# Attention inner loop: score multiply moved from GpSimd to VectorE, drains switched off, a fourth probability slot, a later Wo load

## Chip, cores and metric

The kernel runs as one launch on the 8 cores of one Trainium2 chip. Every core computes one batch element of 2048 x 1024 and nothing is exchanged between cores. The metric is the device time of the slowest core, in microseconds (us).

## What is computed

One pre-norm transformer layer in the reference's words, cut to what matters:

```python
def attn(x, ...):                       # H = 16 heads, dk = 64, N = 2048
    Q, K, V = proj(x, Wq), proj(x, Wk), proj(x, Wv)
    scores = Q @ K.T / sqrt(dk) + mask  # mask: -0.25*log(i-j) below the diagonal, -inf above
    return softmax(scores) @ V @ Wo + bo

def ffn(x, ...):                        # complex linear layer, W_real/W_imag unfolded from G1, G2
    out_real = x_real @ W_real.T - x_imag @ W_imag.T + bias_real
    out_imag = x_real @ W_imag.T + x_imag @ W_real.T + bias_imag

x = x + attn(layernorm(x)); x = x + ffn(layernorm(x))
```

The additive mask is applied as a factor after the exponential: exp(score + mask) = exp(score) * decay, with decay = (i-j)^-0.25 held in the table `decayS`.

## The kernel before, in words

Instructions are collected per engine in a list (`P.emit`) and each list is run in order; between engines there are only the waits that are written out (semaphores tE, vE, aE, pE for TensorE, VectorE, ScalarE, GpSimd, and one per DMA group). The helper line L39 is the wait itself. DMAs are issued by SyncE (SP) and GpSimd (POOL), in order with what else these engines have to do.

The stages on each core:

- Layer norm and transposes of 16 row tiles, the decay table beside them, then Q and K of head pair 0 (`emit_qk_compute`, L371 and L382) and V (L459, L469).
- Eight head pairs. In each, 40 steps run over four chunks c of 512 queries; chunk c has 4c+4 key tiles mt of 128. One step k is: `emit_ST`, two score matmuls into `stP` (L567, L573; 64 rows each, side by side); `emit_exp`, one ScalarE exponential of 128 x 1024 from PSUM into a slot of `PTb` (L590); `emit_mult`, two GpSimd multiplications of 128 x 512 by the decay table, in place (L604, L609); `emit_attnV`, four matmuls that add into `pv` (L634, L642) and `pr`, the row sums (L649, L655). After the last key tile of a chunk VectorE takes the reciprocal of `pr` (L679) and multiplies `pv` by it into `attn_outT` (L682).
- Between two pairs: Q and K of the next pair, and a bound on its scores (L393 to L429).
- Output projection, second layer norm and feed-forward over 16 row tiles (`stageA` L795 to L822, `stageB`, `stageC` L874 to L893).

Two further activities run beside attention. `emit_wbuild_unit` builds the feed-forward weights `WfS`: SP loads `g1b` and `g2b` (L494, L497), GpSimd multiplies and adds them into `Wacc` (L502, L507, L509) and, after 16 and after 32 units, copies to `WfS` (L517 to L532, drain L535). Four units are emitted after each pair. `emit_qk_weights` loads Wq and Wk of the pair after next from the GpSimd queue (L347, L351). `WoS` is loaded from the GpSimd queue after pair 5 (L720).

The order within a pair is the one in the loop: step k emits its score matmuls and exponential, the multiplication of step k-1, which waits for the exponential of step k, and attnV of step k-2, which waits for the multiplication of step k-1:

```python
for k in range(S):
    emit_ST(k)
    emit_exp(k)
    if k >= 1:
        emit_mult(k - 1, er[k])
    if k >= 2:
        emit_attnV(k - 2, pgate=mrr[k - 1])
```

With `PARANOID` on, the semaphore of a step is raised by a separate drain behind the work: L580 (TensorE, behind the score matmuls), L595 (ScalarE), L615 (GpSimd) and, at a chunk's last key tile, L661 (TensorE). L696 and L699 are drains at the end of a pair that do not depend on `PARANOID`.

Of the kernel before, what the change touches and what calls it, by code (L numbers as in the profile page):

```python
# [9 lines left out]
BF16 = mybir.dt.bfloat16  # L10
# [4 lines left out]
SEQ, D, H, DK = 2048, 1024, 16, 64  # L15
NT = SEQ // 128
FT = D // 128
# [43 lines left out]


DEBUG_TAPS = False
PARANOID = True


def build_program():
# [29 lines left out]
    P = Plan()  # L97

    with ExitStack() as TOP:
        E = TOP.enter_context  # L100
# [23 lines left out]
        xnrot = E(nc.sbuf_tensor("xnrot", [128, 2 * 1024], BF16))  # L124
        sqscr = E(nc.sbuf_tensor("sqscr", [128, 1024], F32))
        stat = E(nc.sbuf_tensor("stat", [128, 96], F32))
        WoS = E(nc.sbuf_tensor("WoS", [128, FT * D], BF16))
        identS = E(nc.sbuf_tensor("identS", [128, 128], BF16))
        ones1 = E(nc.sbuf_tensor("ones1", [1, 128], BF16))
        ones64 = E(nc.sbuf_tensor("ones64", [128, 64], BF16))  # L130
# [188 lines left out]
        QTs = attnscope.enter_context(nc.sbuf_tensor("QTs", [128, 2 * SEQ], BF16))  # L319
        KTs = attnscope.enter_context(nc.sbuf_tensor("KTs", [128, 2 * SEQ], BF16))  # L320
        V = attnscope.enter_context(nc.sbuf_tensor("V", [128, NT * 1024], BF16))
        PTb = attnscope.enter_context(nc.sbuf_tensor("PTb", [128, 3 * 1024], BF16))
        Wqp = attnscope.enter_context(nc.sbuf_tensor("Wqp", [128, 2 * 1024], BF16))
        Wkp = attnscope.enter_context(nc.sbuf_tensor("Wkp", [128, 2 * 1024], BF16))
        cmS = attnscope.enter_context(nc.sbuf_tensor("cmS", [2, 16], F32))
# [115 lines left out]
        with ExitStack() as WVS:  # L441
            WvS = WVS.enter_context(nc.sbuf_tensor("WvS", [128, FT * 512], BF16))
            for half in range(2):
                lastmm_for_dma = None
                if half == 1:
                    lastmm_for_dma = (tE, tE.v)
                P.emit("gpsimd", lambda g, half=half: g.dma_start(
                    out=WvS[:, :].rearrange("p (t f) -> p t f", t=FT),
                    in_=dwv.rearrange("(t p) f -> p t f", p=128)[:, :, half * 512:(half + 1) * 512]),
                    waits=([lastmm_for_dma] if lastmm_for_dma else []), inc=dWv, k=16)  # L450
                dg_wv = dWv.v
                for mt in range(NT):
                    j, pw = pool.acquire()
                    for tin in range(FT):
                        w = []
                        if tin == 0:
                            w = [(vE, xnT_all), (dWv, dg_wv)] + pw
                        P.emit("tensor", lambda t, j=j, mt=mt, half=half, tin=tin:
                               t.matmul(stP[j][:, 0:512],  # L459
                                        ftv(xnT)[:, tin, mt * 128:(mt + 1) * 128],  # L460
                                        WvS[:, tin * 512:(tin + 1) * 512],
                                        start=(tin == 0), stop=(tin == FT - 1)),
                               waits=w, inc=(tE if tin == FT - 1 else None))
                    mmrec = tE.v
                    evw = [(tE, mmrec)]
                    if mt == 0 and half == 0:
                        evw.append((aE, ae_decay))
                    ev = P.emit("vector", lambda v, j=j, mt=mt, half=half:
                                v.tensor_copy(  # L469
                                    V[:, mt * 1024 + half * 512:mt * 1024 + (half + 1) * 512],  # L470
                                    stP[j][:, 0:512]),
                                waits=evw, inc=vE)
                    v_done = ev
                    pool.release(j, vE, ev)
            P.emit("vector", lambda v: v.drain(fusable=False), inc=vE)
            v_done = vE.v

        gscope = ExitStack()
        Wacc = gscope.enter_context(nc.sbuf_tensor("Wacc", [128, 2048], F32))
# [2 lines left out]

        wb_units = [(part, c, pt) for part in range(2) for c in range(4)
                    for pt in range(4)]
        wb_state = {"gfree": None, "idx": 0, "done": None}

        def emit_wbuild_unit():
            if wb_state["idx"] >= len(wb_units):
# [54 lines left out]
        with ExitStack() as AVS:  # L543
# [7 lines left out]
            for p in range(PAIRS):  # L551
# [30 lines left out]

                def emit_exp(k):
                    j = k % 2
                    slot = (g0 + k) % 3
                    we = [(tE, strec[k])]
                    if (g0 + k - 3) in gav:
                        we.append((tE, gav[g0 + k - 3]))
                    e_ = P.emit("scalar", lambda s, j=j, slot=slot, pi=pi:
                                s.activation(PTb[:, slot * 1024:(slot + 1) * 1024],  # L590
                                             stP[j][:, 0:1024], AF.Exp,
                                             bias=negCS[:, pi:pi + 1]),
                                waits=we, inc=aE)
                    if PARANOID:
                        e_ = P.emit("scalar", lambda s: s.drain(fusable=False), inc=aE)  # L595
                    er[k] = e_
                    stp_wait[j] = [(aE, e_)]
                    exp_by_j[j] = e_

                def emit_mult(k, gate):  # L600
                    c, mt = steps[k]
                    slot = (g0 + k) % 3
                    off = 384 + c * 512 - mt * 128
                    P.emit("gpsimd", lambda g, slot=slot, off=off: g.tensor_mul(  # L604
                        PTb[:, slot * 1024:slot * 1024 + 512],
                        PTb[:, slot * 1024:slot * 1024 + 512],
                        decayS[:, off:off + 512]),
                        waits=[(aE, gate), (aE, ae_decay)])
                    m_ = P.emit("gpsimd", lambda g, slot=slot, off=off: g.tensor_mul(  # L609
                        PTb[:, slot * 1024 + 512:(slot + 1) * 1024],  # L610
                        PTb[:, slot * 1024 + 512:(slot + 1) * 1024],
                        decayS[:, off:off + 512]),
                        inc=pE)
                    if PARANOID:
                        m_ = P.emit("gpsimd", lambda g: g.drain(fusable=False), inc=pE)  # L615
                    mrr[k] = m_

                def emit_attnV(k, pgate=None):
# [1 line left out]
                    c, mt = steps[k]  # L620
                    cpi = c % 2
                    nmt = 4 * c + 4
                    slot = (g0 + k) % 3
                    wv_ = [(pE, pgate if pgate is not None else mrr[k])]
                    if mt == 0:
                        wv_.append((vE, v_done))
                        wv_.append((vE, ve_ones))
# [68 lines left out]
                dr = P.emit("scalar", lambda s: s.drain(fusable=False), inc=aE)  # L696
                emit_mult(S - 1, dr)
                emit_attnV(S - 2, pgate=mrr[S - 1])
                pdr = P.emit("gpsimd", lambda g: g.drain(fusable=False), inc=pE)  # L699
                emit_attnV(S - 1, pgate=pdr)  # L700
                gstep = g0 + S
                pool.free_req[0] = (aE, exp_by_j[0]) if exp_by_j[0] else None
# [13 lines left out]
                            out=taps["t_negc"], in_=negCS[:, :]), inc=dG, k=16)  # L716
                for _ in range(4):
                    emit_wbuild_unit()
                if p == 5:
                    P.emit("gpsimd", lambda g: g.dma_start(  # L720
                        out=WoS[:, :].rearrange("p (t f) -> p t f", t=FT),
                        in_=dwo.rearrange("(t p) f -> p t f", p=128)),
                        inc=dWo, k=16)
                    dg_wo = dWo.v
            attn_done_t = tE.v
            P.emit("vector", lambda v: v.drain(fusable=False),
                   waits=[(vE, aev_last)], inc=vE)
# [3 lines left out]
        gscope.close()  # L731
        attnscope.close()

        boS = TOP.enter_context(nc.sbuf_tensor("boS", [1, D], F32))
        bfHi = TOP.enter_context(nc.sbuf_tensor("bfHi", [1, D], BF16))
        bfLo = TOP.enter_context(nc.sbuf_tensor("bfLo", [1, D], BF16))
        with nc.sbuf_tensor("bfS", [1, D], F32) as bfS:
            P.emit("sync", lambda s: s.dma_start(out=bfS[:, :], in_=dbf),
                   inc=dBf, k=16)
            ds_bf = dBf.v  # L740
            P.emit("vector", lambda v, bfS=bfS: v.tensor_copy(bfHi[:, :], bfS[:, :]),
                   waits=[(dBf, ds_bf), (vE, attn_done_v)], inc=vE)
# [1 line left out]
            P.emit("vector", lambda v, bfS=bfS: v.tensor_sub(  # L744
                bfLo[:, :], bfS[:, :], bfHi[:, :]), waits=[(vE, ve_bfhi)])
            ve_bflo = P.emit("vector", lambda v: v.drain(fusable=False), inc=vE)
        P.emit("sync", lambda s: s.dma_start(out=boS[:, :], in_=dbo), inc=dBo, k=16)
        ds_bo = dBo.v
        x2 = TOP.enter_context(nc.sbuf_tensor("x2", [128, NT * 1024], F32))
        outbuf = TOP.enter_context(nc.sbuf_tensor("outbuf", [128, 2 * 1024], F32))  # L750
# [270 lines left out]
```

How the kernel before makes its waits and increments, by code:

```python
        def op(e, w=w, build_fn=build_fn, inc=inc, k=k):  # L37
            for (h, val) in w:
                e.wait_ge(h, val)
            ins = build_fn(e)
            if inc is not None:
                ins.then_inc(inc.h, k)
```

## Time and profile before

| | |
|---|---|
| median of 3 runs | 2628.57 us (2616.21 to 2629.66) |
| profiled execution | 2626.3 us |
| its span, slowest core (core 3) | 2624.7 us |
| spans of the other cores | 2602.0 to 2616.4 us |
| mean granted TensorE clock | 0.598 to 0.603 |
| busy share of the span: TensorE, VectorE, ScalarE, GpSimd | 37%, 16%, 16%, 34% |
| attention with the projections between pairs | about 262 to 2263 us of the span |

The span runs from the first to the last instruction of the core; 1.6 us of the profiled time lie outside it. Times in the rows are us from the span's start. In the rows PE is TensorE, PEld its weight loads, DVE VectorE, ACT ScalarE, POOL GpSimd, SP SyncE; an engine name with a q behind it is its sequencer (waits, drains). The granted clock is a fraction of TensorE's full 2.4 GHz.

### The profile page before, as it was taken

Reading aid. Unit: us, or ns where it says so; the run is one execution under the profiler, and the core shown is the slowest. Engines: PE = TensorE matmul, PEld = TensorE weight load, DVE = VectorE, ACT = ScalarE, POOL = GpSimd, SP = SyncE. Lnnn points to the kernel's source line nnn. Section 1 sums busy time; section 2 is a strip of 40 time slices with the busy share of each in tenths; the row PEclk is TensorE's granted clock in tenths of the full one; section 3 lists DMA queues with packets and bytes.
Section 4 is the critical chain, followed back from the end, with each engine's and each line's share of the span. In section 5 each row is a group of like instructions: output and inputs, shape, how many; then the busy total and the mean of one; then the engine's idle time right before and its main releaser. Section 6 shows DMA issues by size and latency. Waiting matters only on the chain.

```text
span 2624.7 us, 14696 instructions; the slowest of 8 cores (2602.0 to 2624.7 us)
## 1 busy us (share of the span) xinstructions
PE 959.8 (37%) x3672; PEld 275.9 (11%) x3672; DVE 432.9 (16%) x523; ACT 423.8 (16%) x475; POOL 891.2 (34%) x768
## 2 busy tenths in 40 slices
PE   0158222422242224223422432242224222265656
PEld 0023000100010001000100100010001000021222
DVE  5533000110011002000100010011001100153333
ACT  0010221211121122121212112121211221000000
POOL 2210433343443434334443433343334334410000
PEclk9988555655565556555655555555556555577777
DMA  2131000100010001000100100012001000101011
GB/s 76 56 57 16 0 0 0 41 0 0 0 40 0 0 0 41 0 0 6 34 0 0 24 16 0 0 32 40 0 0 33 0 0 0 40 33 64 33 64 48
DMA packets 39397, 52.57 MB, mean 20 GB/s; under 512 B 21782, under 2 KB 23830, under 8 KB 39192
## 3 DMA queue, kind: packets, MB, share of 16 engines
q1 hardware_dynamic: 18520, 43.25, 5.1%
q0 software_dynamic: 20800, 8.39, 3.0%
q8 instruction: 37, 0.61, 0.1%
q14 instruction: 40, 0.33, 0.0%
HBM read 51.63 MB, written 8.39 MB: 23 GB/s over the span
## 4 chain that ended last, share of the span: by engine, by line
PEldq 16%; POOL 16%; POOLq 15%; PE 15%; ACT 14%; issue 9%; DVE 7%; DMA 4%; PEld 2%; DVEq 1%; ACTq 1%; SPq 0%
PEldq L580 15%; POOLq L615 14%; POOL PTb L604 14%; ACT PTb L590 13%; PE stP L371 5%; PE psF L874 3%; DMA xrot<-x 3%; PE stP L459 2%; DVE stat L218 1%; PE psW L807 1%; PEld pv L634 1%; PEld pr L655 1%; POOL sqscr L216 1%; DVE stat L232 1%; PEldq L39 1%
## 5 line engine op out<-in xcount | busy, mean ns | idle before, releaser
L604 POOL TENSOR_TENSOR PTb<-PTb,decayS 128x512 bf16<-128x512 bf16 x320 | 367.6, 1149 | 1143.8 <-ACTq L595 1102.7
L634 PE MATMUL pv<-PTb,V 128*64 128x512 bf16 x320 | 193.8, 606 | 1265.0 <-POOLq L615 1252.9
L590 ACT ACTIVATE PTb<-stP,negCS 128x1024 bf16<-128x1024 f32 x320 | 356.5, 1114 | 1456.2 <-PEq L580 1452.4
L679 DVE RECIPROCAL recipS<-pr 128x512 f32<-128x512 f32 x32 | 107.5, 3358 | 1704.0 <-PEq L661 1704.0
L609 POOL TENSOR_TENSOR PTb<-PTb,decayS 128x512 bf16<-128x512 bf16 x320 | 367.5, 1148 | 0.0
L642 PE MATMUL pv<-PTb,V 128*64 128x512 bf16 x320 | 202.7, 633 | 0.0
L649 PE MATMUL pr<-PTb,ones 128*64 128x512 bf16 x320 | 202.7, 633 | 0.0
L655 PE MATMUL pr<-PTb,ones 128*64 128x512 bf16 x320 | 202.7, 633 | 0.0
L567 PE MATMUL stP<-QTs,KTs 64*128 64x512 bf16 x320 | 191.5, 599 | 20.0 <-issue 11.2
L573 PE MATMUL stP<-QTs,KTs 64*128 64x512 bf16 x320 | 193.3, 604 | 0.0
L634 PEld LDWEIGHTS pv<-PTb,V 128*64 128x64 bf16 x320 | 41.2, 129 | 1418.4 <-issue 1418.4
L216 POOL TENSOR_TENSOR sqscr<-x 128x1024 f32<-128x1024 f32 x16 | 30.3, 1892 | 249.7 <-DVE stat L218 236.4
L874 PE MATMUL psF<-WfS,xnT 128*128 128x512 bf16 x256 | 93.4, 530 | 0.0
L240 ACT ACTIVATE stat<-stat 128x1 f32<-128x1 f32 x32 | 6.5, 203 | 440.2 <-DVEq L235 440.2
L807 PE MATMUL psW<-WoS,attn_outT 128*128 128x512 bf16 x256 | 65.6, 402 | 29.0 <-DVEq L776 27.5
L216 POOL TENSOR_TENSOR sqscr<-xrot 128x1024 f32<-128x1024 f32 x16 | 31.7, 1980 | 113.6 <-DMA xrot<-x 109.5
L296 PE MATMUL psT<-identS,xnrot 128*128 128x128 bf16 x128 | 16.2, 306 | 142.4 <-DVEq L258 142.4
L371 PE MATMUL stP<-xnT,Wqp 128*128 128x512 bf16 x256 | 66.2, 424 | 4.0 <-PEq L661 3.5
L459 PE MATMUL stP<-WvS,xnT 128*128 128x512 bf16 x256 | 60.7, 403 | 11.9 <-DMA WvS<-wv 11.7
L567 PEld LDWEIGHTS stP<-QTs,KTs 64*128 64x128 bf16 x320 | 32.0, 100 | 268.6 <-issue 268.6
L371 PE MATMUL stP<-xnT,Wkp 128*128 128x512 bf16 x256 | 58.1, 386 | 0.0
L507 POOL TENSOR_TENSOR g1b<-g1b,g2b 128x512 f32<-128x512 f32 x24 | 31.5, 1311 | 69.7 <-DMA g2b<-g2rep 68.9
(86 smaller groups left out, 923.3 us busy)
## 6 DMA issues: line engine op xcount, KB each, us to landing
xrot<-x SPq DMA_DIRECT2D x32, 512.0 KB, 4.9
g1b<-g1rep SPq DMA_DIRECT2D x32, 256.0 KB, 2.7
g2b<-g2rep SPq DMA_DIRECT2D x32, 256.0 KB, 3.1
out<-outbuf SPq DMA_DIRECT2D x8, 1024.0 KB, 4.9
Wqp<-wq POOLq DMA_DIRECT2D x8, 256.0 KB, 5.4
Wkp<-wk POOLq DMA_DIRECT2D x8, 256.0 KB, 6.8
WvS<-wv POOLq DMA_DIRECT2D x2, 1024.0 KB, 14.1
WoS<-wo POOLq DMA_DIRECT2D x1, 2048.0 KB, 18.9
```

The costliest lines, as they stand in the source:

```text
L371: t.matmul(stP[j][:, 0:512], Wt[:, pi * 1024 + tin * 128:pi * 1024 + (tin + 1) * 128], ftv(xnT)[:, tin, c * 512:(c + 1) * 512], start=(tin ...
L567: P.emit("tensor", lambda t, j=j, pi=pi, mt=mt, c=c: t.matmul(stP[j][:, 0:512], KTs[0:64, pi * SEQ + mt * 128:pi * SEQ + (mt + 1) * 128], ...
L573: P.emit("tensor", lambda t, j=j, pi=pi, mt=mt, c=c: t.matmul(stP[j][:, 512:1024], KTs[64:128, pi * SEQ + mt * 128:pi * SEQ + (mt + 1) * 128],
L580: P.emit("tensor", lambda t: t.drain(fusable=False), inc=tE)
L590: s.activation(PTb[:, slot * 1024:(slot + 1) * 1024], stP[j][:, 0:1024], AF.Exp, bias=negCS[:, pi:pi + 1]),
L604: P.emit("gpsimd", lambda g, slot=slot, off=off: g.tensor_mul(PTb[:, slot * 1024:slot * 1024 + 512], PTb[:, slot * 1024:slot * 1024 + 512] ...
L609: m_ = P.emit("gpsimd", lambda g, slot=slot, off=off: g.tensor_mul(PTb[:, slot * 1024 + 512:(slot + 1) * 1024], PTb[:, slot * 1024 + 512:( ...
L615: m_ = P.emit("gpsimd", lambda g: g.drain(fusable=False), inc=pE)
L634: t.matmul(pv[cpi][0:64, :], V[:, mt * 1024 + h0 * 64:mt * 1024 + h0 * 64 + 64], PTb[:, slot * 1024:slot * 1024 + 512], start=(mt == 0), s ...
L642: t.matmul(pv[cpi][64:128, :], V[:, mt * 1024 + h1 * 64:mt * 1024 + h1 * 64 + 64], PTb[:, slot * 1024 + 512:(slot + 1) * 1024], start=(mt ...
L649: t.matmul(pr[cpi][0:64, :], ones64[:, :], PTb[:, slot * 1024:slot * 1024 + 512], start=(mt == 0), stop=islast, tile_position=(0, 0), skip ...
L655: t.matmul(pr[cpi][64:128, :], ones64[:, :], PTb[:, slot * 1024 + 512:(slot + 1) * 1024], start=(mt == 0), stop=islast, tile_position=(0, ...
```

## The change

- `PARANOID` becomes False: the drains at L580, L595, L615 and L661 are not emitted, and the matmul, exponential or multiplication in front raises the semaphore itself.
- `emit_mult` issues its two multiplications on VectorE instead of GpSimd, and attnV waits for vE instead of pE. The drain at the end of a pair (L699) becomes VectorE's.
- `PTb` has four slots instead of three, so the exponential waits for the attnV of four steps back instead of three.
- `WoS` is no longer held during attention: it is allocated after it, in memory that attention used, and its load waits for the last attention matmul. The small loads of bias rows (`bfS`, `boS`) wait for that too.
- The first load of `emit_wbuild_unit` waits for the last V matmul.

The weight-build units stay where they were in the GpSimd list; with the multiplications gone that list holds, during attention, only these units and the loads of `emit_qk_weights`.

```diff
-PARANOID = True
+PARANOID = False
...
-        PTb = attnscope.enter_context(nc.sbuf_tensor("PTb", [128, 3 * 1024], BF16))
+        PTb = attnscope.enter_context(nc.sbuf_tensor("PTb", [128, 4 * 1024], BF16))
...
+            v_mm_done = tE.v
...
-        wb_state = {"gfree": None, "idx": 0, "done": None}
+        wb_state = {"gfree": (tE, v_mm_done), "idx": 0, "done": None}
...
-                    slot = (g0 + k) % 3
+                    slot = (g0 + k) % 4
                     we = [(tE, strec[k])]
-                    if (g0 + k - 3) in gav:
-                        we.append((tE, gav[g0 + k - 3]))
+                    if (g0 + k - 4) in gav:
+                        we.append((tE, gav[g0 + k - 4]))
...
-                    P.emit("gpsimd", lambda g, slot=slot, off=off: g.tensor_mul(
+                    P.emit("vector", lambda v, slot=slot, off=off: v.tensor_mul(
                         PTb[:, slot * 1024:slot * 1024 + 512],
                         PTb[:, slot * 1024:slot * 1024 + 512],
                         decayS[:, off:off + 512]),
                         waits=[(aE, gate), (aE, ae_decay)])
-                    m_ = P.emit("gpsimd", lambda g, slot=slot, off=off: g.tensor_mul(
+                    m_ = P.emit("vector", lambda v, slot=slot, off=off: v.tensor_mul(
                         PTb[:, slot * 1024 + 512:(slot + 1) * 1024],
                         PTb[:, slot * 1024 + 512:(slot + 1) * 1024],
                         decayS[:, off:off + 512]),
-                        inc=pE)
-                    if PARANOID:
-                        m_ = P.emit("gpsimd", lambda g: g.drain(fusable=False), inc=pE)
+                        inc=vE)
...
-                    wv_ = [(pE, pgate if pgate is not None else mrr[k])]
+                    wv_ = [(vE, pgate if pgate is not None else mrr[k])]
...
-                pdr = P.emit("gpsimd", lambda g: g.drain(fusable=False), inc=pE)
+                pdr = P.emit("vector", lambda v: v.drain(fusable=False), inc=vE)
...
-                if p == 5:
-                    P.emit("gpsimd", lambda g: g.dma_start(
-                        out=WoS[:, :].rearrange("p (t f) -> p t f", t=FT),
-                        in_=dwo.rearrange("(t p) f -> p t f", p=128)),
-                        inc=dWo, k=16)
-                    dg_wo = dWo.v
...
+        WoS = TOP.enter_context(nc.sbuf_tensor("WoS", [128, FT * D], BF16))
+        P.emit("gpsimd", lambda g: g.dma_start(
+            out=WoS[:, :].rearrange("p (t f) -> p t f", t=FT),
+            in_=dwo.rearrange("(t p) f -> p t f", p=128)),
+            waits=[(tE, attn_done_t)], inc=dWo, k=16)
+        dg_wo = dWo.v
...
-        P.emit("sync", lambda s: s.dma_start(out=boS[:, :], in_=dbo), inc=dBo, k=16)
+        P.emit("sync", lambda s: s.dma_start(out=boS[:, :], in_=dbo),
+               waits=[(tE, attn_done_t)], inc=dBo, k=16)
```

## Rows read from the trace of the kernel before

**Rows 1.** The page's chain that ended last, shares by line

```profile
PEldq L580 15%; POOLq L615 14%; POOL PTb L604 14%; ACT PTb L590 13%; PE stP L371 5%; PE psF L874 3%; DMA xrot<-x 3%; PE stP L459 2%; DVE stat L218 1%; PE psW L807 1%; PEld pv L634 1%; PEld pr L655 1%; POOL sqscr L216 1%; DVE stat L232 1%; PEldq L39 1%
```

**Rows 2.** The chain in order of time, one step: start, length, what

```profile
1052.23 1.40 PEldq L580
...
1053.76 1.11 ACT PTb L590
...
1055.11 1.15 POOL PTb L604
1056.26 1.18 POOLq L615
...
1057.83 1.39 PEldq L580
```

**Rows 3.** Timeline, a chunk's end and the step after: start, length, instruction

```profile
1045.50 0.61 PE L634 MATMUL pv<-PTb,V 128*64 128x512 bf16 x1 [4.00 <-POOLq L615]
...
1046.76 3.36 DVE L679 RECIPROCAL recipS<-pr 128x512 f32<-128x512 f32 x1 [28.03 <-PEq L661]
...
1050.22 0.69 DVE L682 TENSOR_TENSOR attn_outT<-pv,recipS 128x512 bf16<-128x512 f32 x1
...
1051.98 0.61 PE L634 MATMUL pv<-PTb,V 128*64 128x512 bf16 x1 [4.47 <-POOLq L615]
...
1057.58 0.60 PE L634 MATMUL pv<-PTb,V 128*64 128x512 bf16 x1 [4.00 <-POOLq L615]
```

**Rows 4.** Groups by line, shapes apart: busy us, mean ns, idle before

```profile
L604 POOL TENSOR_TENSOR PTb<-PTb,decayS 128x512 bf16<-128x512 bf16 x320 | 367.6, 1149 | 1143.8 <-ACTq L595 1102.7 <-ACTq L696 26.8 <-issue 14.4
...
L507 POOL TENSOR_TENSOR g1b<-g1b,g2b 128x512 f32<-128x512 f32 x24 | 31.5, 1311 | 69.7 <-DMA g2b<-g2rep 68.9 <-issue 0.7
...
L305 DVE COPY xnT<-psT 128x1024 bf16<-128x1024 bf16 x16 | 11.1, 692 | 24.2 <-PE psT L296 24.2
...
L393 DVE TENSOR_TENSOR qsqT<-QTs 128x2048 bf16<-128x2048 bf16 x8 | 9.8, 1225 | 103.5 <-ACT KTs L382 103.5
```

**Rows 5.** The chain between two pairs: hand-overs without the optional drains

```profile
1006.00 0.70 ACT KTs L382
...
1006.79 1.23 DVE qsqT L393
...
1008.88 0.69 DVE cmS L405
...
1009.71 0.52 PE stP L400
```

**Rows 6.** Timeline around the start of pair 5

```profile
1771.36 1.29 DVE L393 TENSOR_TENSOR qsqT<-KTs 128x2048 bf16<-128x2048 bf16 x1
1771.72 2.06 POOL L509 TENSOR_TENSOR Wacc<-Wacc,g1b 128x512 f32<-128x512 f32 x1
...
1773.73 1.28 DVE L405 TENSOR_REDUCE cmS<-stP 2x1 f32<-2x512 f32 x2 [1.08 <-PE stP L400]
...
1793.00 1.15 POOL L604 TENSOR_TENSOR PTb<-PTb,decayS 128x512 bf16<-128x512 bf16 x1 [8.15 <-issue]
```

**Rows 7.** Timeline from attention's last matmul to the output projection

```profile
2262.21 0.63 PE L655 MATMUL pr<-PTb,ones 128*64 128x512 bf16 x1
...
2292.16 1.21 DVE L768 TENSOR_TENSOR boS<-psBO,boS 1x1024 f32<-1x1024 f32 x1 [8.21 <-POOLq L535]
...
2295.65 3.57 PE L807 MATMUL psW<-WoS,attn_outT 128*128 128x512 bf16 x8 [27.46 <-DVEq L776]
```

**Rows 8.** DMA issues by line: count, KB each, us from issue to landing

```profile
WoS<-wo POOLq DMA_DIRECT2D x1, 2048.0 KB, 18.9
```

**Rows 9.** Stretches: length, busy us of PE, PEld, DVE, ACT, POOL, clock, DMA, GB/s

```profile
1007.60:1013.20 5.60, 1.80 (x4) 0.32 (x4) 4.57 (x6) 0.00 (x0) 2.17 (x2) 0.70 0.28 94
...
1013.20:1018.80 5.60, 2.18 (x4) 0.32 (x4) 3.17 (x9) 0.40 (x2) 1.15 (x1) 0.50 0.31 94
...
1038.40:1044.00 5.60, 1.60 (x6) 0.32 (x6) 0.00 (x0) 1.11 (x1) 2.26 (x3) 0.50 0.00 0
```

More of the change, by code:

```diff
@@ L126, in build_program @@
         stat = E(nc.sbuf_tensor("stat", [128, 96], F32))
-        WoS = E(nc.sbuf_tensor("WoS", [128, FT * D], BF16))
         identS = E(nc.sbuf_tensor("identS", [128, 128], BF16))
@@ L601, in emit_mult @@
                     c, mt = steps[k]
-                    slot = (g0 + k) % 3
+                    slot = (g0 + k) % 4
                     off = 384 + c * 512 - mt * 128
-                    P.emit("gpsimd", lambda g, slot=slot, off=off: g.tensor_mul(
+                    P.emit("vector", lambda v, slot=slot, off=off: v.tensor_mul(
                         PTb[:, slot * 1024:slot * 1024 + 512],
@@ L622, in emit_attnV @@
                     nmt = 4 * c + 4
-                    slot = (g0 + k) % 3
-                    wv_ = [(pE, pgate if pgate is not None else mrr[k])]
+                    slot = (g0 + k) % 4
+                    wv_ = [(vE, pgate if pgate is not None else mrr[k])]
                     if mt == 0:
@@ L738, in build_program @@
             P.emit("sync", lambda s: s.dma_start(out=bfS[:, :], in_=dbf),
-                   inc=dBf, k=16)
+                   waits=[(tE, attn_done_t)], inc=dBf, k=16)
             ds_bf = dBf.v
```

## Prediction, made before the changed kernel was run

> **What bounds the kernel now.** I read the page first, for its chain that ended last [rows 1]. Four entries of 13% to 15% stand at its head: TensorE's drain behind the score matmuls (L580), GpSimd's drain (L615), GpSimd's first multiplication (L604) and ScalarE's exponential (L590). Together they are over half of the span, and no engine is busy for more than 37% of it. That is what a loop looks like in which the engines take turns.
>
> The chain in order of time shows one turn [rows 2]. From 1052.23 TensorE's sequencer waits 1.40 for attnV and the next scores, ScalarE works 1.11 from 1053.76, GpSimd multiplies twice from 1055.11 to 1057.44, and at 1057.83 TensorE's sequencer is back at the same wait, 5.60 us after the first. The code says why. TensorE's list has the scores of step k+1 behind attnV of step k-2, which waits for the multiplication of step k-1, which waits for the exponential of step k, which waits for the scores of step k. Nothing of the next turn can start early, so a microsecond saved anywhere in the turn is saved 320 times.
>
> Third came the timeline at a chunk's end [rows 3]. An ordinary step runs from attnV to attnV in 57.58 - 51.98 = 5.60; the one with the reciprocal takes 51.98 - 45.50 = 6.48. VectorE needs 3.36 for the reciprocal and 0.69 for the product behind it, all beside the chain, since VectorE has nothing else to do in the loop.
>
> **The multiplication.** Before, it holds the chain for 57.44 - 55.11 = 2.33 [rows 2]: two of 1149 ns [rows 4], slightly overlapped, and the drain. The trace has no VectorE product of 512 bf16 columns out of SBUF. The nearest is L393, same operation and types with 2048 columns: 1225 ns [rows 4]. A bf16 copy of 1024 columns, L305, takes 692 [rows 4]; the line through the two has 533 ns per 1024 columns and 159 ns fixed, so 512 columns cost 159 + 266 = 425 ns. Two VectorE instructions in a row overlap a little: two of L405, 0.69 each [rows 5], fill 1.28 [rows 6], 0.10 less than the sum. The pair then costs 2 x 0.425 - 0.10 = 0.75. Bounds: below, a quarter of L393 with nothing fixed, 0.306 each, 0.51 the pair; above, the 0.69 of L682 for 512 columns [rows 3], 1.28 the pair. I take 0.75, as L393 is the same instruction in all but its length.
>
> The Trainium skill (VectorE: DVE Perf Modes, the section on the TRN2 errata) has a cycle table with a smaller fixed part, 58 cycles, by which 512 columns at two a cycle would take an estimated 0.33 us and the time would be about 2083. The same section says that the table comes out too low against local measurement; the row, with 159 ns fixed, is on the side of the measurement.
>
> **The hand-overs.** Scores done to exponential: 1052.23 + 1.40 to 1053.76, 0.13 [rows 2]; it stays, though the drain in it may save up to some 0.05. Exponential done to multiplication: 1054.87 to 1055.11, 0.24 before, with the drain L595. Without one, ScalarE to VectorE took 1006.70 to 1006.79, 0.09, for one wait [rows 5]; the multiplication has two, so 0.15. Multiplication to attnV: 0.14 before, and VectorE to TensorE without a drain 1009.57 to 1009.71, 0.14 [rows 5]. From attnV's start until the scores are done, 1051.98 to 1053.63, 1.65 stay [rows 2, 3].
>
> New step: 1.65 + 0.13 + 1.11 + 0.15 + 0.75 + 0.14 = 3.93, against 5.60. The saving of 1.67 holds for all 40 steps of a pair, also at its ends, where two multiplications follow each other on the chain: 8 x 40 x 1.67 = 534.
>
> **What is late next: the reciprocal.** In VectorE's list the reciprocal and its product now stand in front of the next multiplication, which TensorE's next attnV waits for, and behind that everything. After attnV of a chunk's last step starts, the reciprocal starts 1.26 later, then come 3.36, 0.10 and 0.69 [rows 3], a hand-over of 0.10, the multiplications 0.75, 0.14 to attnV. That attnV opens a chunk and waits for four semaphores. Of the 6.48 - 5.60 = 0.88 that this step is longer before, the drain L661 goes; an even split leaves 0.44. Sum 6.84, that is 2.91 over the new step, where it was 0.88 over the old: 2.03 lost. A pair has three such places (behind its last chunk no multiplication follows), so 24 x 2.03 = 49 lost.
>
> **GpSimd's weight build.** Its units no longer queue behind multiplications. Each batch of four waits behind `emit_qk_weights`, whose gate opens when the projections between the pairs are done, so it starts there and runs into the next pair; the last twelve units run into pair 5. From the code I count some 22 of 32 units, about 50 GpSimd instructions of 1.31 us [rows 4], beside attention. A two-input VectorE instruction and GpSimd hold each other up: L509 took 2.06 where it met L393, and began its real work when L393 ended at 1772.65 [rows 6]; now a multiplication can be the one that waits. An instruction of 1.3 plus the 0.75 of the pair, in a step of 3.93, meets about every second time and costs half its length: 50 x 0.5 x 0.64 = 16 lost. Bounds: nothing, and 50 x 1.31 = 65.
>
> The Trainium skill (SBUF — State Buffer, the section on who interferes with whom) states it as an exclusive lock for whole instructions, against a VectorE instruction with two SBUF inputs; the trace agrees with its 2.06.
>
> **WoS and the end.** Before, GpSimd stood for 8.15 ahead of a multiplication of pair 5 [rows 6], just behind the WoS load in its list; usually that is 0.3 to 0.5 there, so 8 gained. Before, from the last attention matmul's end at 2262.84 to the output projection at 2295.65 pass 32.8 us, spent on the last four weight units and copies, which the boS sum waits for [rows 7]. These are now long done. In their place the WoS load starts at about 2263.0 on that scale, lands after 18.9 [rows 8], at 2281.9; the 16 bias matmuls behind it cost 16 x 0.446 = 7.1 by L807's eight in 3.57 [rows 7], and the boS steps 3.5 more: 2292.6, 3 gained. If the x tiles loaded beside it slow the load, this gain is lost; the bias rows are hidden by it.
>
> **Edits at nothing.** The fourth slot: the exponential of step k comes behind attnV of step k-3 anyway, through TensorE's order, so neither slot wait ends last. The late start of the weight build: hidden behind 2000 us of attention. If that cover were gone, each unit's two loads would cost a few microseconds.
>
> **Sum**, against the profiled execution: 2626.3 - 534 + 49 + 16 - 8 - 3 = 2146. The median of the runs is 2.3 above the profiled one, which is within what I can say.
>
> **The rivals.**
> 1. TensorE's clock rises. The loop now runs at 0.50, the 1.2 GHz level, with 1.60 busy in 5.60, 29% [rows 9]; the new step has the same 1.6 in 3.93, 41%. Against: with 2.18 in 5.60, 39%, between the pairs, the grant stayed at 0.50, and with 1.80 it was on its way down, mean 0.70 [rows 9]. For: no stretch with just this rhythm exists. At 2.4 GHz at most half of the 1.65 goes, 0.8 in 296 steps, 237: about 1910.
> 2. The product takes as long as L682, 0.69: 0.53 more per step, 170: about 2316. L393 speaks against it.
> 3. Weight build and multiplications collide at each chance, 49 over my term: 2195.
> 4. The other side: VectorE's multiplication is no faster than GpSimd's. It decides from 0.75 + 480/320 = 2.25 a pair, 1.13 each. The only 512-column row above that is the reciprocal, 3.36 [rows 3]; at its price the pair takes 6.7 and the kernel about 4050. L393 speaks against that at four times the length.
> 5. The change doesn't do what it says: the turn-taking isn't broken by the fourth slot. That is my forecast, and it has no price.
>
> **How the numbers follow.** Forecast 0.78, rival 1 0.10, rival 2 0.05, rival 3 0.05, rival 4 0.02. The forecast's low end has the pair at 0.51 (-77) and the drain's 0.05 a step (-16): 2050 in round numbers. Its high end has rival 3, 2195, and 0.1 a step more in hand-overs, 32: 2225 in round numbers. Rivals 1, 2 and 4, 0.17, are left out. All cases but rival 4 are faster by far more than 0.5%, about what a measurement of this kernel can tell from no change: faster 0.97, same 0.01, slower 0.02.
>
> **What would show it.** L604 on VectorE at about 0.42; attnV to attnV 3.9 in ordinary steps, about 6.8 at 24 chunk ends, where the multiplication follows L682; the clock at 0.50 in the loop; weight units early in the pairs; some 19 us without matmuls behind attention, ended by the WoS landing. Wrong would be: another clock, multiplications near 0.7, or a step whose chain skips one of the three engines.

## The result and the profile after

The changed kernel takes 2148.7 us, the median of eight runs (2140.06 to 2150.97), against 2624.75 (2616.21 to 2629.66) for the kernel before on the same chip: a ratio of 0.818, 95% interval 0.817 to 0.820. The profiled execution took 2149.11, with a span of 2147.6 on the slowest core. The forecast was 2146 with a range of 2050 to 2225.

First the page of the kernel after: busy time of the engines, and the chain that ended last by engine and by line.

```profile
PE 972.7 (45%) x3672; PEld 278.4 (13%) x3672; DVE 692.6 (32%) x1163; ACT 422.1 (20%) x475; POOL 164.6 (8%) x128
...
PE 42%; DVE 24%; ACT 15%; issue 10%; DMA 5%; DVEq 2%; POOL 1%; ACTq 1%; SPq 0%; POOLq 0%
```

GpSimd has all but left the chain, which it shared in [rows 1] (now 1%); VectorE stands in its place, and still no engine is busy for half of the span. The chain in order of time (start, length, what) shows an ordinary step, a chunk's end and the start of the next chunk on core 7, to be laid beside [rows 2, 3].

```profile
886.52 0.60 PE pv L632
...
887.58 0.54 PE stP L567
888.12 0.02 PE stP L573
...
888.28 1.12 ACT PTb L590
...
889.56 0.42 DVE PTb L604
889.99 0.35 DVE PTb L609
...
890.47 0.60 PE pv L632
...
891.71 3.37 DVE recipS L677
...
895.17 0.06 DVE attn_outT L680
...
895.78 0.42 DVE PTb L604
896.20 0.35 DVE PTb L609
896.54 0.45 issue
896.99 0.61 PE pv L632
```

From attnV to attnV an ordinary step takes 890.47 - 886.52 = 3.95, where it was 5.60, and the engines still take turns in the same order. The chunk's end takes 896.99 - 890.47 = 6.52, where it was 6.48: it has become longer than before, because the reciprocal and its product now stand in the chain. The busy time per stretch (length, then PE, PEld, DVE, ACT, POOL, granted clock, DMA share, GB/s) for an ordinary step and this chunk's end:

```profile
882.56:886.52 3.96, 1.61 (x7) 0.33 (x8) 0.76 (x2) 1.11 (x1) 0.00 (x0) 0.50 0.00 0
890.47:896.99 6.52, 1.61 (x6) 0.32 (x7) 4.71 (x4) 1.11 (x1) 0.00 (x0) 0.50 0.00 0
```

The clock is at 0.50, the 1.2 GHz level, as in [rows 9]. For an account by stages I took, on each core of the profiled executions, the first score matmul, the last attnV and the first matmul of the output projection (psW), and averaged over the eight cores:

| stage, us | before | after |
|---|---|---|
| start to first score matmul | 256.8 | 254.9 |
| attention, to the last attnV | 1997.9 | 1519.8 |
| gap to the output projection | 33.5 | 28.5 |
| output projection to the end | 323.5 | 331.3 |

The gap is read in the timeline of after (start, length, engine, line, names; in brackets the idle time before and what ended it):

```profile
1774.20 0.63 PE L653 MATMUL pr<-PTb,ones 128*64 128x512 bf16 x1
...
1775.40 0.96 POOL L727 DMA_DIRECT2D WoS<-wo  x1 [481.54 <-PE pr L653]
...
1792.46 6.28 PE L760 MATMUL psBO<-WoS,bvS 128*1 128x512 bf16 x16 [17.63 <-DMA WoS<-wo]
...
1802.54 3.57 PE L806 MATMUL psW<-WoS,attn_outT 128*128 128x512 bf16 x8 [3.80 <-DVEq L775]
```

GpSimd has long finished the weight build and stands idle for 481.54 until attention ends; the landing of WoS then releases TensorE. From the last attention matmul's end at 1774.83 to psW pass 27.7, where it was 32.8 [rows 7].

### The profile page after: what moved, and what is told of

Same layout as the page of the kernel before. It is cut to its first block, busy times and chain, and to the rows that moved or that the text cites. A ratio compares the mean times of both kernels' runs of the same rounds, so it can differ in the third digit from the quotient of the medians.

```text
span 2147.6 us, 13707 instructions; the slowest of 8 cores (2123.6 to 2147.6 us)
## 1 busy us (share of the span) xinstructions
PE 972.7 (45%) x3672; PEld 278.4 (13%) x3672; DVE 692.6 (32%) x1163; ACT 422.1 (20%) x475; POOL 164.6 (8%) x128
## 4 chain that ended last, share of the span: by engine, by line
PE 42%; DVE 24%; ACT 15%; issue 10%; DMA 5%; DVEq 2%; POOL 1%; ACTq 1%; SPq 0%; POOLq 0%
ACT PTb L590 15%; PE pv L632 9%; PE stP L567 7%; DVE PTb L604 6%; PE pr L647 6%; PE stP L370 6%; DVE PTb L609 5%; PE psF L873 4%; DVE recipS L677 4%; DMA xrot<-x 4%; PE stP L458 3%; PE psW L806 2%; DVE stat L217 2%; POOL sqscr L215 1%; DVE cmS L404 1%
## 5 line engine op out<-in xcount | busy, mean ns | idle before, releaser
L604 DVE TENSOR_TENSOR PTb<-PTb,decayS 128x512 bf16<-128x512 bf16 x320 | 145.7, 455 | 914.1 <-ACT PTb L590 888.2
L609 DVE TENSOR_TENSOR PTb<-PTb,decayS 128x512 bf16<-128x512 bf16 x320 | 143.5, 449 | 0.0
L873 PE MATMUL psF<-WfS,xnT 128*128 128x512 bf16 x256 | 98.7, 555 | 0.0
L806 PE MATMUL psW<-WoS,attn_outT 128*128 128x512 bf16 x256 | 76.1, 451 | 5.3 <-DVEq L775 3.8
L346 POOL DMA_DIRECT2D Wqp<-wq x8 | 7.4, 929 | 835.1 <-PE stP L370 835.1
L399 PE MATMUL stP<-qsqT,hselS 128*2 128x512 bf16 x64 | 32.1, 532 | 48.8 <-DVEq L396 39.3
L892 DVE TENSOR_TENSOR outbuf<-psF,x 128x1024 f32<-128x1024 f32 x16 | 19.6, 1225 | 106.8 <-PE psF L883 106.8
## 6 DMA issues: line engine op xcount, KB each, us to landing
WoS<-wo POOLq DMA_DIRECT2D x1, 2048.0 KB, 16.7
```

Of the source, the lines that this page charges most:

```text
L604: P.emit("vector", lambda v, slot=slot, off=off: v.tensor_mul(PTb[:, slot * 1024:slot * 1024 + 512], PTb[:, slot * 1024:slot * 1024 + 512] ...
L609: m_ = P.emit("vector", lambda v, slot=slot, off=off: v.tensor_mul(PTb[:, slot * 1024 + 512:(slot + 1) * 1024], PTb[:, slot * 1024 + 512:( ...
L873: t.matmul(psF[j][:, ch * 512:(ch + 1) * 512], ftv(xnT)[:, tin, i * 128:(i + 1) * 128], WfS[:, tin * D + ch * 512:tin * D + (ch + 1) * 512 ...
```

## The experiments

Three theories stood at the start. The turn-taking theory: the chain of [rows 2] is the loop, every microsecond in it counts 320 times, and the gain comes from the cheaper multiplication alone. The drain theory: the drains that head [rows 1] cost what the page gives them. The overlap theory: the fourth slot and the freed GpSimd let steps run into each other. All kernels below compute the whole output. Each time is a median, with the ratio to the kernel before on the same chip and its 95% interval.

**b_nodrain: the kernel before, drains off.** `PARANOID = True` becomes `False`.

> The kernel before with PARANOID off and nothing else. Theory (the drains only mark the end of work that the next engine waits for anyway): a step loses 0.05 at L580, 0.05 at L595 and about 0.08 at L615, some 0.15 to 0.18 of 5.60, and 24 chunk ends lose up to 0.4 each, so 48 to 57 plus 10: about 2560 to 2570 against 2625. Rival (the drains themselves are the cost, as their 29% of the chain would suggest): a gain of over 200, at most 2420.

2556.5 us, ratio 0.973 (0.970 to 0.976); attention 66 shorter. The chain in order of time on core 3:

```profile
1051.42 0.60 PE pv L634
...
1053.18 1.12 ACT PTb L590
...
1054.50 1.15 POOL PTb L604
1055.65 1.12 POOL PTb L609
1056.77 0.14 issue
1056.90 0.60 PE pv L634
```

The step is 5.48 instead of 5.60: the drains cost 0.12 of it, where 0.15 to 0.18 was expected, though two of them head the page's chain [rows 1]. What the chain booked on a drain was the wait for the work in front of it, and that work is still there. Of the 66, the ordinary steps thus give 320 x 0.12 = 38, and 24 chunk ends another 11 (0.33 over an ordinary step, where it was 0.77 in the mean); the rest lies mostly at the starts of the pairs.

One drain did cost more, which the expectation had missed: GpSimd's behind the WoS load. It is the pause of [rows 6]; they show the start of pair 6, counted from 0 as in the code, and not of pair 5. The line L615 of the kernel before (times in ns: least, median, most):

```profile
L615 POOLq DRAIN  x320: 2011/2314/10152, 264.6 to 2258.5; - x160
```

The longest, 10.15 us, started at 1782.60 and ended 0.16 after WoS had landed, and so it is on all eight cores: 5.85 to 10.15 long, ended 0.16 after the landing. From a pair's first score matmul to its first attnV pass 12.4 to 16.7 there and 9.01 in the pairs before it, 5.7 more in the mean of the cores. Without drains GpSimd multiplies on while the same load is under way, and the same stretch takes 8.02, as in the other pairs.

**a_drain: the kernel after, drains on**, with VectorE's drain behind its second multiplication.

```diff
-PARANOID = False
+PARANOID = True
...
+                    if PARANOID:
+                        m_ = P.emit("vector", lambda v: v.drain(fusable=False), inc=vE)
```

> The changed kernel with PARANOID on again, and a drain behind VectorE's multiplications too. Theory: 0.13 to 0.18 a step come back, 42 to 58, the chunk ends nearly nothing since the reciprocal covers them: about 2190 to 2207 against 2149. Rival (drains are a large part of the gain): over 2250.

2187.0 us, ratio 0.832 (0.830 to 0.835); attention 39 longer than after, just under what was expected. Of the 478 that attention gained, the drains are thus 39 taken off last or 66 taken off first (6 of these 66 are the pause, which the later WoS load takes away too); the rest is the multiplication's move and what came with it.

**a_3slots: the kernel after with three slots**, `4 * 1024` and `% 4` back to 3.

> The changed kernel with three slots in PTb instead of four. Theory (the slot wait never ends last): the same time within 0.3%, 2143 to 2155, and ordinary steps of 3.95. Rival (the fourth slot is part of the gain): at least 1% slower.

2145.6 us, ratio 0.819 (0.817 to 0.821) beside 0.818 (0.817 to 0.820): no difference. The overlap theory falls for this kernel, as far as the fourth slot is concerned.

**a_defer: the reciprocal behind the next multiplications.** It is emitted after the next step's `emit_mult`, the product one step later still.

```diff
-                        rc = P.emit("vector", lambda v, cpi=cpi: v.reciprocal(
...
+                        pend["todo"] = [do_rc, do_ae]
...
                         emit_mult(k - 1, er[k])
+                        if pend["todo"]:
+                            pend["todo"].pop(0)()
```

> The changed kernel with the reciprocal emitted behind the next step's multiplications and its product one step later. Theory (at a chunk's end the next multiplication waits in VectorE's list behind reciprocal and product): the 24 chunk-end steps fall from 6.52 to about 4.4 to 4.6, the 0.45 left being attnV's extra waits and up to 0.2 of the reciprocal that doesn't fit beside a step: 46 to 50 less, about 2100. Rival (those steps are long because of TensorE's own waits at a chunk's start): no change, 2149.

2094.7 us, ratio 0.797 (0.795 to 0.799); attention 51 shorter, a little more than expected. The timeline at a chunk's end:

```profile
870.87 0.61 PE L633 MATMUL pv<-PTb,V 128*64 128x512 bf16 x1 [2.35 <-DVE PTb L610]
...
874.60 3.35 DVE L679 RECIPROCAL recipS<-pr 128x512 f32<-128x512 f32 x1
...
875.14 0.61 PE L633 MATMUL pv<-PTb,V 128*64 128x512 bf16 x1 [2.66 <-DVE PTb L610]
...
878.20 0.42 DVE L605 TENSOR_TENSOR PTb<-PTb,decayS 128x512 bf16<-128x512 bf16 x1 [0.25 <-ACT PTb L591]
...
879.10 0.61 PE L633 MATMUL pv<-PTb,V 128*64 128x512 bf16 x1 [2.35 <-DVE PTb L610]
```

The reciprocal ends at 877.95, 0.25 before the exponential lets the next multiplication start: it fits into VectorE's pause, and attnV follows attnV after 3.96. The step in front, from 870.87, still has 4.27; the 0.31 over an ordinary step are the longer waits of the chunk's first attnV.

**a_wb_late and a_wb_after: the weight build away from attention.** In the first all 32 units are emitted behind the loop of pairs, in the second their first load also waits for the last attention matmul (the line with `gfree`, which only a_wb_after has).

```diff
-                for _ in range(4):
-                    emit_wbuild_unit()
             attn_done_t = tE.v
+            wb_state["gfree"] = (tE, attn_done_t)
+            for _ in range(32):
+                emit_wbuild_unit()
```

> The changed kernel with all 32 weight-build units behind attention instead of four per pair. Theory (a multiplication that meets a GpSimd instruction is held up): L604 and L609 take 0.425 and 0.42 in the mean instead of 0.455 and 0.449, and attention, from the first score matmul to the last attnV, falls by about 17 from its mean of 1520; the exposed build then adds some 190 to 220, so the time is about 2330 to 2350. Rival (VectorE and GpSimd don't hold each other up, the longer means have another cause): means and attention unchanged.

> The changed kernel with all 32 weight-build units behind attention, and their first load gated on the last attention matmul, which the earlier run lacked. Theory (a multiplication that meets a GpSimd instruction is held up): L604 and L609 fall to 0.425 and 0.42 in the mean from 0.455 and 0.449, and attention, first score matmul to last attnV, from 1520 to about 1503 in the mean of the cores; behind attention the build adds 24 x 6.3 + 8 x 4.9 plus 15 of copies, so the whole takes about 2330 to 2345. Rival (the longer means have another cause): means and attention unchanged.

The first is a miss: 2155.6 us, ratio 0.820 (0.817 to 0.823), and it didn't do what was meant. The slices of the page (busy tenths of GpSimd, 40 equal slices of the span), first a_wb_late:

```profile
POOL 2220000000000000000000234410000000110100
```

and a_wb_after:

```profile
POOL 2220000000000000000000000000002434100000
```

Without a gate, and by the code, nothing in GpSimd's list held the units back once the last projection weights were issued, so they ran from 55% to 68% of the span, inside attention. The expectation had overlooked that the multiplications used to pace this list. The run still says something: with 64 to 70 GpSimd instructions inside the loops instead of 53 or 54, attention takes 1527.9, 8 longer than after.

The second did it: 2322.2 us in its one run, somewhat under what was expected. The units now fill the gap (227.9 instead of 28.5), and attention runs without them. The groups by line, after first (busy, mean ns):

```profile
L604 DVE TENSOR_TENSOR PTb<-PTb,decayS 128x512 bf16<-128x512 bf16 x320 | 145.7, 455 | 914.1 <-ACT PTb L590 888.2 <-ACTq L694 25.9
L609 DVE TENSOR_TENSOR PTb<-PTb,decayS 128x512 bf16<-128x512 bf16 x320 | 143.5, 449 | 0.0
```

and a_wb_after:

```profile
L604 DVE TENSOR_TENSOR PTb<-PTb,decayS 128x512 bf16<-128x512 bf16 x320 | 135.9, 425 | 915.3 <-ACT PTb L590 889.5 <-ACTq L694 25.9
L609 DVE TENSOR_TENSOR PTb<-PTb,decayS 128x512 bf16<-128x512 bf16 x320 | 133.8, 418 | 0.0
```

Attention takes 1499.5, so the collisions cost 1519.8 - 1499.5 = 20. The longer multiplications show 19 of it: 145.7 - 135.9 for L604, and 143.5 - 133.8 for L609. On each core 24 to 30 of the 640 multiplications of after take over 0.5, and none here; a_wb_late, with 32 to 37 of them, has attention 28 longer than this run.

**a_wos_early: the WoS load back behind pair 5**, with `PTb` at three slots to make room for it.

```diff
+                if p == 5:
+                    P.emit("gpsimd", lambda g: g.dma_start(
+                        out=WoS[:, :].rearrange("p (t f) -> p t f", t=FT),
```

> The changed kernel with WoS loaded behind pair 5 on GpSimd's queue as before the change, and three slots to make room. Theory (with the weight build out of the way, only the WoS load stands between attention and the output projection, 16.7 to 18.9 long): from the last attnV to the first output-projection matmul about 9 to 11 instead of 28, so 17 to 20 less, about 2130. Rival (another load or the boS steps end that gap): under 5 less, 2145 or more.

2124.6 us, ratio 0.810 (0.809 to 0.812). The gap falls from 28.5 to 11.3, close to the 9 to 11 expected, and the stage behind it by 5, which wasn't; attention is 1517.7, so the load beside it costs nothing there now: with no drain in GpSimd's loop the pause of [rows 6] doesn't come back with the early load. The late load, and the bias matmuls behind it, are the price that the change pays for the memory.

**a_relax: two gates moved to the step's own data.** It tests the turn-taking theory at its root: if the order of waits is the loop, taking each wait to its own step must break it.

```diff
-                        emit_mult(k - 1, er[k])
+                        emit_mult(k - 1, er[k - 1])
...
-                        emit_attnV(k - 2, pgate=mrr[k - 1])
+                        emit_attnV(k - 2, pgate=mrr[k - 2])
```

> The changed kernel with two gates moved by one step: the multiplication of step k-1 waits for its own exponential instead of that of step k, and attnV of step k-2 for its own multiplication instead of that of step k-1. Theory (the engines take turns only because of these two gates): the steps overlap, and the slowest engine sets them, ScalarE with 1.11 and its hand-over, about 1.3 to 1.4 a step, plus 1 to 2 at 24 chunk ends; attention falls from 1520 by 320 x 2.6 and more, the time is 1270 to 1400, and TensorE's granted clock in the loop leaves 0.50. Rival (TensorE's list order or the slots keep the turn): less than 5% off, over 2040.

1344.4 us, ratio 0.514 (0.512 to 0.515); attention 724.7. The timeline on core 1, up to a chunk's end:

```profile
638.47 3.12 ACT L590 ACTIVATE PTb<-stP,negCS 128x1024 bf16<-128x1024 f32 x3 [0.42 <-PE stP L573]
...
640.43 3.35 DVE L677 RECIPROCAL recipS<-pr 128x512 f32<-128x512 f32 x1
...
640.98 0.38 PE L632 MATMUL pv<-PTb,V 128*64 128x512 bf16 x1 [0.85 <-DVE PTb L609]
...
643.89 0.69 DVE L680 TENSOR_TENSOR attn_outT<-pv,recipS 128x512 bf16<-128x512 f32 x1
...
645.39 0.61 PE L632 MATMUL pv<-PTb,V 128*64 128x512 bf16 x1 [3.47 <-DVE PTb L609]
...
646.93 0.63 PE L632 MATMUL pv<-PTb,V 128*64 128x512 bf16 x1
...
651.89 0.38 PE L632 MATMUL pv<-PTb,V 128*64 128x512 bf16 x1
...
652.89 0.38 PE L632 MATMUL pv<-PTb,V 128*64 128x512 bf16 x1
```

Three exponentials in a row take 3.12: the steps overlap. The shortest step takes 652.89 - 651.89 = 1.00, with ScalarE busy almost throughout (three exponentials of 1.11 fill 3.12, so one begins about 0.1 before the last one's end). The reciprocal now stops the loop for 645.39 - 640.98 = 4.41. Two stretches on that core, one of 200 us and the one behind this stop (order as above):

```profile
560.00:760.00 200.00, 132.72 (x668) 37.98 (x666) 124.93 (x220) 104.59 (x110) 28.96 (x24) 0.82 0.15 37
...
645.39:649.00 3.61, 3.61 (x16) 0.77 (x16) 1.75 (x6) 1.42 (x2) 0.00 (x0) 0.55 0.00 0
```

The granted clock is 0.82 over the 200 us, and matmuls of 0.61 become 0.38. Behind the stop, in which TensorE was busy for 0.94 of 4.41, the grant is 0.55, the matmuls are back at 0.61, and TensorE, busy for all of the 3.61, sets a step of 646.93 - 645.39 = 1.54. So the time came out as forecast, but partly by luck: the forecast had 1.3 to 1.4 for every step and 1 to 2 for a chunk's end, and the trace shows steps mostly between 1.00 and 1.54, and 3.41 over the shortest one at a chunk's end.

**a_relax_3: the same with three slots.**

> As the run with the two gates moved, with three slots instead of four. Theory (attnV of step k-3 stands ahead of the scores of step k in TensorE's list, so the exponential never waits for a slot, whatever the gates): the same time as with four slots within 0.5%. Rival (the fourth slot pays once the steps overlap): at least 2% slower than with four.

1351.2 us, ratio 0.515 (0.514 to 0.516) beside 0.514 (0.512 to 0.515), and attention 725.5 beside 724.7: far from the rival's 2%. Even where steps overlap, the fourth slot is not what lets them.

**relax_defer, relax_split, relax_split_wos: the findings put together.** The first has a_relax, a_defer and a_wos_early with three slots. The second has a_relax with the reciprocal in four pieces of 128 columns, one behind each of the next multiplication pairs, and otherwise after's WoS and slots. The third is the second with WoS early and three slots.

```diff
+                        pend["todo"] = [lambda q=q: do_rc(q) for q in range(4)] + [do_ae]
```

> The two gates moved, the reciprocal in one piece behind the next multiplications with its product a step later, WoS loaded behind pair 5, three slots. Theory (in the overlapped loop the stop at a chunk's end is VectorE's 4.05 of reciprocal and product in one block, wherever it stands): the move in the list saves little, at most 0.7 at 24 ends, and the WoS load 17 to 20: 1344 becomes 1305 to 1327. Rival (as in the loop with turns, the place in the list is what costs): 24 x 2 and more, below 1290.

> The changed kernel with the two gates moved, and the reciprocal cut into four pieces of 128 columns, one behind the multiplications of each of the next four steps, the product in the step after. Theory (VectorE's block of 4.05 stops a loop of 1.04 a step for over 4 at each of 24 chunk ends): pieces of about 0.96 leave a delay of 0.7 at most per step, so a chunk end costs 2 to 3 instead of some 4.4 and attention falls by 35 to 60: 1285 to 1310. Rival (VectorE's total work, not its blocks, sets the loop): no change, 1335 to 1350.

> As the run with the reciprocal in four pieces, with WoS loaded behind pair 5 again and three slots. Theory (stages add up, since attention and what follows it don't overlap): 17 to 20 less than with the late load, as in the loop with turns. Rival (the early load now meets the faster loop's GpSimd or VectorE work): under 10 less.

1306.3 (ratio 0.499, 0.497 to 0.501), 1281.3 (0.488, 0.486 to 0.491) and 1259.8 us (0.481, 0.479 to 0.482). The first lies where it was expected: attention is 704.4, 20 less than in a_relax, and the gap 11.2 instead of 28.2. The third is 22 under the second, with the gap at 11.7 instead of 28.2 and attention unchanged (655.3 and 656.1), so the stages do add up, as expected. Splitting gave more than expected: attention 724.7 to 656.1. The timeline of the third, with pieces of the reciprocal between exponentials:

```profile
609.97 1.11 ACT L592 ACTIVATE PTb<-stP,negCS 128x1024 bf16<-128x1024 f32 x1 [0.35 <-PE stP L575]
610.12 0.95 DVE L680 RECIPROCAL recipS<-pr 128x128 f32<-128x128 f32 x1
...
611.45 1.11 ACT L592 ACTIVATE PTb<-stP,negCS 128x1024 bf16<-128x1024 f32 x1 [0.36 <-PE stP L575]
```

A step with a piece takes 611.45 - 609.97 = 1.48, 0.48 over the shortest step. Four of them make 1.92, against 4.41 - 1.00 = 3.41 for the stop: 24 x 1.49 = 36 of the 69 (the step with the product, also somewhat longer, isn't counted). Most of the rest goes with the clock, which is no longer lost behind every chunk's end: of a core's 320 first attnV matmuls 98 to 110 take over 0.5 in a_relax, and 49 to 61 in relax_split. Some 49 fewer steps at 1.54 instead of 1.00 make 26, an estimate from these counts. The mean granted clock went from 0.81 or 0.82 to between 0.83 and 0.85. The last kernel is the best of all, 41% below the changed one.

## Why the prediction was right

| term, us | forecast | measured | from |
|---|---|---|---|
| 320 steps | -534 | -532 | before against a_wb_after, chunk ends and pause taken out |
| 24 chunk ends | +49 | +44 | 2.58 over an ordinary step, before 0.77 |
| collisions | +16 | +20 | a_wb_after |
| WoS pause | -8 | -6 | pair 6 of before, mean of the cores |
| between the pairs | 0 | -5 | 30.4 to 29.7, seven times |
| gap | -3 | -5 | stages |
| start | 0 | -2 | stages |
| output projection to the end | 0 | +8 | stages |

The attention terms make 532 - 44 - 20 + 6 + 5 = 479, measured 478; the whole is 2626.3 - 2149.1 = 477 between the two profiled executions, forecast 480. The mechanism was right, and each term came within 8. That the sum came within 3 is partly luck, since the misses of the terms cancel. The late start of the weight build was not run by itself.

**The step.** Nearly all of the gain is here. Its parts were forecast as 1.65, 0.13, 1.11, 0.15, 0.75 and 0.14; the chain after has 1.62, 0.14, 1.12, 0.16, 0.78 and 0.13. The multiplication's price was read from a neighbour four times as long: 425 ns, and the median of L604 is 426. The line was drawn through a product and a copy, and the copy, L305, reads PSUM (`psT`); that both lie on one line was assumed. It holds: the line through the product's own 426 and 1225 passes 692 at 1024 columns, which is the copy's time. Rival 2, at 0.69, and rival 4 are out. By the cycle table in the Trainium skill (VectorE: DVE Perf Modes, the section on the TRN2 errata) it would have been an estimated 0.33 and the time 2083; the measurement decides for the row.

**The chunk's end** was mis-sized by 0.32 after the change. The product was counted with 0.69 and a hand-over of 0.10, but the next multiplication starts 895.78 - 895.17 = 0.61 after the product's start, 0.18 less. The group of the product shows that it still takes its time:

```profile
L680 DVE TENSOR_TENSOR attn_outT<-pv,recipS 128x512 bf16<-128x512 f32 x32 | 22.1, 692 | 3.3
```

So two VectorE instructions in a row overlap here as the pair of multiplications does, which the forecast had allowed for in the pair alone. The waits in front of the chunk's first attnV took 0.45 instead of 0.58. The 6.48 of the kernel before was a long instance, too: its 24 chunk ends take 6.32 to 6.36 in the median, 0.77 over an ordinary step in the mean and not 0.88. That the reciprocal is what is late next was right; a_defer took it off the chain: a chunk's end and the step behind it then take 4.27 + 3.96 instead of 6.52 + 3.96, which is 24 x 2.25 = 54 by the chain, and attention got 51.

**The weight build.** Collisions cost 20, between the forecast's 16 and rival 3's 65. The counts were right: 22 units (on one core 21) with 53 or 54 instructions run inside the loops, and the 24 to 30 long multiplications are about one for every second of them. But each of these is some 0.8 longer than the others, where 0.64 was forecast. One of them in the timeline of after:

```profile
1230.29 1.26 POOL L507 TENSOR_TENSOR g1b<-g1b,g2b 128x512 f32<-128x512 f32 x1 [4.12 <-DMA g2b<-g2rep]
1230.30 1.54 DVE L604 TENSOR_TENSOR PTb<-PTb,decayS 128x512 bf16<-128x512 bf16 x1 [3.51 <-ACT PTb L590]
1231.70 1.26 POOL L509 TENSOR_TENSOR Wacc<-Wacc,g1b 128x512 f32<-128x512 f32 x1
1231.76 1.48 DVE L609 TENSOR_TENSOR PTb<-PTb,decayS 128x512 bf16<-128x512 bf16 x1
```

L604 starts 0.01 behind a GpSimd instruction and takes 1.54 instead of 0.42, and the next one meets L509. The exclusive lock that the Trainium skill states (SBUF — State Buffer, the section on who interferes with whom) agrees with that; no run here shows the mechanism itself.

**The clock.** Rival 1 didn't come: with 1.61 busy in 3.96 the grant stayed at 0.50, as it had with 2.18 in 5.60 [rows 9]. It did come in a_relax, on top of the overlap: a step at the low clock takes 1.54 there and one at the high clock 1.00, so 2.41 of the 2.95 between an ordinary step and the shortest one don't need the clock.

**The pause.** The forecast took it for the load's and used core 3 alone, where it is the longest (7.65). It was the drain behind the load, 5.7 in the mean; the change takes away both.

**The gap.** WoS landed 16.7 after its start instead of 18.9, and the bias matmuls took 6.28 instead of 7.1; against that the load started 0.57 after the last matmul instead of 0.16.

**The tail** was put at nothing in the forecast: 8 longer, and unevenly so (325 to 345 by core, before 318 to 329). The stretches of 1810 to 2120 on core 5 and on core 7:

```profile
1810.00:2120.00 310.00, 190.85 (x731) 68.47 (x730) 126.62 (x173) 6.49 (x32) 28.38 (x15) 0.75 0.13 46
```

```profile
1810.00:2120.00 310.00, 200.67 (x688) 67.35 (x687) 122.90 (x170) 6.49 (x32) 30.27 (x16) 0.67 0.13 44
```

Core 7, with a tail of 345.1, had a granted clock of 0.67, and did fewer matmuls in more busy time. So the loss goes with a lower clock. Why the clock is lower there stays open. The four other kernels with the early load (b_nodrain, a_wos_early, relax_defer, relax_split_wos) have mean tails of 325.8 to 327.4, the nine with the late load 327.6 to 332.4; that fits a loss with the longer gap ahead of the output projection, but a_wb_after, which has the longest gap, is at 327.7, which speaks against it. Part of the 8 may be scatter: b_nodrain, which changes nothing there, is 2.7 above the kernel before, and a_wb_late, with the same code there as the changed kernel, 3.7 below it.

## What to carry to other kernels

When a chain of waits passes through every engine once per step and none is busy half of the time, look first at which step each wait names: a faster operation shortens the turn at best, another slot did nothing here, and moving two gates by one step took another 804 us off. An operation that moves to another engine also joins that engine's list, so ask which long instruction there will stand in front of it, and whether it can be emitted later or in pieces. A drain's share in a chain is mostly the wait for the work ahead of it; its cost is what its removal gives. Look for the one drain that took much longer than the others: here it waited for a load.

## What was not expected of the hardware

GpSimd's drain behind a 2 MB load of GpSimd's own queue ended 0.16 after the load had landed, on all eight cores, and took up to 10.15 instead of 2.31; without drains GpSimd worked on while the load was under way. The reciprocal's time follows its length closely: 3.36 for 512 columns, 0.94 for 128. And TensorE's clock repaid the overlap: in a_relax its mean over the span was 0.81 to 0.82 on every core, where it had been 0.61 to 0.62, without any change to a matmul.
